# A third score bank, with projections, turned maxima and routing sums placed in the maxima's bank pairs

**Profile.** How to read it: one execution, slowest core, us unless ns; L and a number is a source line. 1 busy time by engine, 2 the same in 40 slices (tenths; PEclk the granted TensorE clock), 3 DMA queues, 4 the chain that set the end, 5 groups by cost and what they waited for, 6 DMA issues and landing times.

```text
span 561.9 us, 13118 instructions
## 1 busy us (share of the span) xinstructions
PE 482.3 (86%) x4823; PEld 282.7 (50%) x4823; DVE 420.0 (75%) x861; ACT 343.4 (61%) x648; POOL 269.2 (48%) x471
## 2 busy tenths in 40 slices
PE   1989997668787897998698897989999999898897
PEld 1446663223333443343244443447999999644454
DVE  4888748998979978879999866774756656786552
ACT  4556664035757575567456865666666666775873
POOL 3796752425736547546456988850200000066760
PEclk9999999555979997899899998999999999999999
DMA  8899997734424336226225557964644432456651
GB/s 262 281 230 259 311 297 268 240 95 141 117 65 138 93 111 176 86 74 176 86 60 162 177 182 256 318 168 103 149 132 108 111 95 68 131 167 221 198 171 38
DMA packets 97958, 91.62 MB, mean 163 GB/s; under 512 B 30855, under 2 KB 88967, under 8 KB 97887
## 3 DMA queue, kind: packets, MB, share of 16 engines
q1 hardware_dynamic: 88856, 72.56, 43.3%
q0 software_dynamic: 5152, 14.53, 8.7%
q10 hardware_dynamic: 3888, 3.70, 2.1%
HBM read 43.92 MB, written 40.50 MB: 150 GB/s over the span
## 4 chain that ended last, share of the span: by engine, by line
PE 60%; DVE 21%; ACT 8%; issue 4%; DMA 3%; POOL 3%; SPq 0%; DVEq 0%; ACTq 0%; POOLq 0%
PE ps L1485 11%; PE ps L1596 9%; DVE mx L1066 9%; PE ps L1351 9%; PE ps L1465 7%; PE ps L1586 6%; ACT pr_all L963 6%; PE ps L1513 4%; PE ps L1587 3%; DVE mx L1061 3%; PE ps L1388 2%; PE ps L1495 2%; PE ps L1382 2%; PE ps L1460 1%; ACT ysb L899 1%
## 5 line engine op out<-in xcount | busy, mean ns | idle before, releaser
L963 ACT ACTIVATE pr_all<-ps 128x512 f32<-128x512 f32 x320 | 177.5, 597 | 93.7 <-PE ps L1465 91.5
L1066 DVE TENSOR_REDUCE mx<-ps 128x2 f32<-128x768 f32 (+1 forms) x192 | 157.3, 863 | 16.4 <-PE ps L1388 14.7
L1465 PE MATMUL ps<-qs,ks 64*128 64x512 f16 (+3 forms) x512 | 109.2, 319 | 20.2 <-ACT pr_all L963 17.2
L775 POOL TENSOR_SCALAR_AFFINE_SELECT pr_all<-pr_all 128x256 f32<-128x256 f32 (+1 forms) x168 | 70.7, 449 | 91.1 <-ACT pr_all L963 90.5
L1485 PE MATMUL ps<-pr_all,vt 128*17 128x512 f32 (+1 forms) x992 | 82.6, 452 | 0.2 <-DVE yqp L1115 0.2
L1388 PE MATMUL ps<-ks,qs 64*128 64x384 f16 (+3 forms) x512 | 80.9, 334 | 0.0
L1382 PE MATMUL ps<-step,pick 64*128 64x128 bf16 (+1 forms) x640 | 59.1, 223 | 24.0 <-DVE mx L1066 19.3
L1465 PEld LDWEIGHTS ps<-qs,ks 64*128 64x128 f16 x512 | 35.7, 98 | 58.8 <-ACT pr_all L963 41.4
L814 POOL DMA_INDIRECT w_low<-sorted_results,pos x16 | 15.3, 959 | 98.5 <-ACT pr_all L963 96.1
L1382 PEld LDWEIGHTS ps<-step,pick 64*128 64x128 bf16 x640 | 30.3, 98 | 61.1 <-DVE mx L1066 35.1
L1596 PE MATMUL ps<-vt,pr_all 128*128 x312 | 57.5, 273 | 0.9 <-DVE pr_all L1266 0.7
(11 more groups left out here) (222 smaller groups left out, 914.5 us busy)
## 6 DMA issues: line engine op xcount, KB each, us to landing
qs<-q_parts SPq DMA_DIRECT2D x64, 100.0 KB
ks<-k_parts SPq DMA_DIRECT2D x64, 96.0 KB
sorted_rows<-ecmp POOLq DMA_DIRECT2D x10, 512.0 KB, 5.7
sorted_results<-pr_all SPq DMA_DIRECT2D x39, 128.0 KB, 1.9
k_parts<-pr_all SPq DMA_DIRECT2D x16, 256.0 KB, 2.7
q_parts<-pr_all SPq DMA_DIRECT2D x16, 256.0 KB, 2.6
w_h<-in_L_ffn_W_dram SPq DMA_DIRECT2D x16, 256.0 KB, 3.9
w_l<-in_L_ffn_W_dram SPq DMA_DIRECT2D x16, 256.0 KB, 3.2
```

The source lines that it names most:

```text
L775: pool.affine_select(out=v, in_=v, compare_op=ALU.is_ge, fill=0.0, base=0, pattern=[[0, blocks], [1, P]], channel_multiplier=-1).then_inc( ...
L963: act.activation(dst, src, ACT.Exp, scale=SCORE).then_inc(exp_made, 1)
L1066: last = dve.tensor_reduce(mx[:, n1 % 2, :, 2 * g + c, t], ps[:, 2 * (u % 2):2 * (u % 2) + 2, c0:c0 + w], AX, ALU.max)
L1465: last = pe.matmul(dst[:, c0:c0 + w], ks[rows, p, 2 * g + i, t * P:(t + 1) * P], qs[rows, p, 2 * g + i, t * P:S], start=not masked, stop=T ...
```

**Old kernel.**

| what | before |
|---|---|
| time, median of 3 runs | 563.33 us (561.94 to 563.72) |
| profiled execution, its own time | 563.7 us |
| its span in the profile | 561.9 us |
| TensorE matmuls busy | 482.3 us (86%) |
| VectorE busy | 420.0 us (75%) |
| ScalarE busy | 343.4 us (61%) |
| chain that ended last | TensorE 60%, VectorE 21%, ScalarE 8% |

**Task.**

```python
xn = layernorm(x)                                  # x: 8 rows x 512 tokens x 256
k, q, v = split(xn @ W_kqv + b_kqv)                # 16 heads of 16
attn = softmax(q @ k.T / 4 + slopes * tril(j - i), masked where j > i)
y = (attn @ v) @ W_proj + b_proj
probs = softmax(xn @ Wg)                           # 4096 tokens, 8 experts
sel = the 512 best tokens of each expert           # top_k per expert
tok2exp = likeliest selecting expert, else likeliest expert
ffn = probs[tok2exp] * (gelu(xn @ W1[e]) @ W2[e])  # e = tok2exp
out = x + y + ffn
```

**Modification.** Scores of rows 0 to 6 take banks 4, 5 and 7 in turn. Turned maxima, the projections of rows 0 to 5 in pairs, and the routing sums take a turn in the maxima's bank pairs, among the units; a list made at build time gives each its place, and each waits for what was two places before it. The search's totals and the turned chances use the value bank 6, between a value copy and the next value product. The slots of search, projections and residuals move accordingly.

```diff
 V_LAST = SLOTS_ROW * (B - 1)
-LAST_BANKS = (4, 5, 0, 1)
-
-STEPS = [(0, u) for u in (1, 6, 12, 18, 24, 29, 34)] + [(n, u) for n in (1, 2) for u in (2, 8, 14, 20)]
+SCORE_BANKS = (4, 5, 7)
+LAST_BANKS = (0, 1, 5, 4)
+assert V_LAST % len(SCORE_BANKS) == 1
+
+STEPS = [(1, 6), (6, 10), (10, 14), (15, 20), (20, 24), (25, 30)] \
+    + [(a + SLOTS_ROW, b + SLOTS_ROW) for a, b in ((-5, 0), (0, 4), (5, 10), (15, 20), (20, 24), (25, 30))] \
+    + [(a + 2 * SLOTS_ROW, b + 2 * SLOTS_ROW) for a, b in ((-5, 0), (0, 4), (5, 10))]
 at_slot = lambda n, u: (n + u // SLOTS_ROW, u % SLOTS_ROW // NSJ, u % NSJ)
-COUNT_AT = {at_slot(n, u): it for it, (n, u) in enumerate(STEPS)}
-TOTAL_AT = {at_slot(n, u + (5 if n else 4)): it for it, (n, u) in enumerate(STEPS)}
-TAKE_AT = {at_slot(n, u + (6 if n else 5)): it for it, (n, u) in enumerate(STEPS)}
+COUNT_AT = {at_slot(0, a): it for it, (a, _) in enumerate(STEPS)}
+TOTAL_AT = {at_slot(0, b): it for it, (_, b) in enumerate(STEPS)}
+TAKE_AT = TOTAL_AT
+TOTALS_BY = lambda v: len([1 for _, b in STEPS if b <= v])
 assert 2 * len(STEPS) == BITS
...
 
-PROJECT = {(2, 1): 0, (2, 5): 1, (3, 3): 2, (3, 6): 3}
-RESIDUAL = {(2, 2): 0, (2, 6): 1, (3, 4): 2, (3, 7): 3}
+PROJECT = {(2, 2): 0, (2, 3): 1, (3, 1): 2, (3, 2): 3}
+RESIDUAL = {(2, 3): 0, (2, 4): 1, (3, 2): 2, (3, 3): 3}
 PROJECT_LAST = {(1, 8): 0, (2, 1): 1, (2, 4): 2, (2, 8): 3}
 RESIDUAL_LAST = {(1, 9): 0, (2, 2): 1, (2, 5): 2, (2, 9): 3}
-PROJECT_ROUTED = {(2, 5): 0, (2, 9): 1, (3, 3): 2, (3, 6): 3}
-RESIDUAL_ROUTED = {(2, 6): 0, (3, 0): 1, (3, 4): 2, (3, 7): 3}
+PROJECT_ROUTED = {(2, 8): 0, (2, 9): 1, (3, 1): 2, (3, 2): 3}
+RESIDUAL_ROUTED = {(2, 9): 0, (3, 0): 1, (3, 2): 2, (3, 3): 3}
 W_AT = (0, 512, 1024, 896)
...
             GROUPS - 3: (4, 6, 6, 11, 14, 13),
-            GROUPS - 2: (3, 5, 5, 9, 0, 0)}.get(y, (5, 7, 7, 10, 13, 13) if y % 2 else (6, 8, 8, 11, 0, 0))
+            GROUPS - 2: (3, 5, 5, 9, 0, 0)}.get(y, (5, 7, 7, 11, 14, 14) if y % 2 else (6, 8, 8, 11, 0, 0))
         if y == G_SPLIT - 1:
...
 ADD_MOE_AT = {at_slot(SPLIT, 2 * t + 15): t for t in range(NT)}
-RES_BY = lambda n, u: TB * (n - 1) + len([1 for g, k in RESIDUAL if NSJ * g + k < u]) if n else 0
+MARKS_AT = {(ROUTED, 0, 8): 1, (ROUTED, 2, 2): 2}
+
+
+def pairs_in_turn():
+    turn = [("unit", u) for u in range(NU * NG)]
+    for n in range(B - 1):
+        places = PROJECT_ROUTED if n == ROUTED else PROJECT
+        for u in range(SLOTS_ROW):
+            at_ = u // NSJ, u % NSJ
+            turn += [("unit", NU * NG + m) for m in UNITS_AT(n, u)]
+            if u == TURN:
+                turn.append(("turned", n + 1))
+            if (n, *at_) == (ROUTED, 0, 0):
+                turn.append(("limits", 1))
+            if (n, *at_) == (ROUTED, 0, 4):
+                turn.append(("over", 1))
+            if (n, *at_) in MARKS_AT:
+                turn.append(("marks", MARKS_AT[(n, *at_)]))
+            if n and at_ in places and places[at_] % 2 == 0:
+                turn.append(("sum", 2 * (n - 1) + places[at_] // 2))
+    return turn
+
+
+IN_TURN = pairs_in_turn()
+PLACE_OF = {item: i for i, item in enumerate(IN_TURN)}
 
...
             if v < V_LAST:
-                return bank[4 + v % 2]
+                return bank[SCORE_BANKS[v % len(SCORE_BANKS)]]
             return bank[LAST_BANKS[(v - V_LAST) % len(LAST_BANKS)]]
+
+        def pair_of(kind, i):
+            p = 2 * (PLACE_OF[kind, i] % 2)
+            return ps[:, p:p + 2, :]
+
+        def sum_bank(n, t):
+            return bank[7][:, 0:E] if n == B - 2 else pair_of("sum", 2 * n + t // 2)[:, t % 2, 0:E]
+
+        def turned_max(n1):
+            return pair_of("turned", n1)[0:HALF, 0, 0:P] if n1 else bank[7][0:HALF, 256:256 + P]
 
...
                     last = dve.tensor_reduce(mx[:, n1 % 2, :, 2 * g:2 * g + 2, 1],
-                                             ps[:, 2 * (u % 2):2 * (u % 2) + 2, :].rearrange("p e (c n) -> p e c n", c=2),
+                                             pair_of("unit", u).rearrange("p e (c n) -> p e c n", c=2),
                                              AX, ALU.max)
...
                     w = P * (t + 1)
-                    last = dve.tensor_reduce(mx[:, n1 % 2, :, 2 * g + c, t], ps[:, 2 * (u % 2):2 * (u % 2) + 2, c0:c0 + w],
-                                             AX, ALU.max)
+                    last = dve.tensor_reduce(mx[:, n1 % 2, :, 2 * g + c, t], pair_of("unit", u)[:, :, c0:c0 + w], AX, ALU.max)
                     c0 += w
...
                     dve.wait_ge(c_in[(n1 - 1) % 2], 64 * ((n1 - 1) // 2 + 1))
-                v = bank[7][0:HALF, 256:256 + P]
+                v = turned_max(n1)
                 mark(dve.tensor_scalar(cc[:, 0, :], v, -1.0 / SHIFT, None, ALU.mult))
...
                 dve.wait_ge(prt_made, 1)
-                mark(dve.tensor_copy(prt, bank[7][:, 0:256]))
+                mark(dve.tensor_copy(prt, bank[6][:, 0:256]))
 
...
                 dve.wait_ge(tot_made, it + 1)
-                mark(dve.tensor_scalar(acc[:, :], bank[7][:, 384:387], float(CAP), None, ALU.is_ge, ALU.add, accum_out=met[:, :]))
+                mark(dve.tensor_scalar(acc[:, :], bank[6][:, 384:387], float(CAP), None, ALU.is_ge, ALU.add, accum_out=met[:, :]))
                 dve.sem_inc(tot_read, 1)
...
                 fl = lambda a_: a_[:, :, :].rearrange("p e t -> p (e t)")
-                mark(dve.tensor_tensor_scan(fl(dst), fl(seg), bank[7][:, 256:512], 0.0, ALU.mult, ALU.add))
+                counts = pair_of("marks", k)[:, 0]
+                mark(dve.tensor_tensor_scan(fl(dst), fl(seg), counts[:, 256:512], 0.0, ALU.mult, ALU.add))
                 mark(dve.tensor_copy(r8[:, 2, :], dst[:, :, NT - 1]))
-                TT(dst[:, :, :], bank[7][:, 0:256].rearrange("p (e t) -> p e t", e=X), dst[:, :, :], ALU.add)
+                TT(dst[:, :, :], counts[:, 0:256].rearrange("p (e t) -> p e t", e=X), dst[:, :, :], ALU.add)
                 dve.sem_inc(marks_read, 1)
...
                 dve.wait_ge(prt_made, 2)
-                mark(dve.tensor_copy(thr8[:, :], bank[7][:, 0:P].rearrange("p (e a) -> p e a", e=X)[:, :, 0]))
+                mark(dve.tensor_copy(thr8[:, :], pair_of("limits", 1)[:, 0, 0:P].rearrange("p (e a) -> p e a", e=X)[:, :, 0]))
                 TT(gtb[:, :, :], pr[:, :, :], e8(thr8), ALU.is_gt)
...
                 dve.wait_ge(tot_made, BITS // 2 + 1)
-                mark(dve.tensor_scalar(r8[:, 0, :], bank[7][:, 384:384 + X], -1.0, float(CAP), ALU.mult, ALU.add))
+                mark(dve.tensor_scalar(r8[:, 0, :], pair_of("over", 1)[:, 0, 0:X], -1.0, float(CAP), ALU.mult, ALU.add))
                 dve.sem_inc(rt_dve, 1)
...
                         if n > 0 and (g, k) in places:
-                            residual(n - 1, places[g, k], bank[7][:, 0:E])
+                            residual(n - 1, places[g, k], sum_bank(n - 1, places[g, k]))
                         if (n, g, k) in ADD_MOE_AT:
...
 
+            def wait_for_pair(kind, i):
+                if PLACE_OF[kind, i] < 2:
+                    return
+                last_kind, j = IN_TURN[PLACE_OF[kind, i] - 2]
+                if last_kind == "unit":
+                    pe.wait_ge(max_made, j + 1)
+                elif last_kind == "turned":
+                    pe.wait_ge(c_made, j + 1)
+                elif last_kind == "sum":
+                    pe.wait_ge(xadd_made, 2 * (j + 1))
+                elif last_kind == "limits":
+                    pe.wait_ge(cnt_made, BITS // 2 + 1)
+                elif last_kind == "over":
+                    pe.wait_ge(rt_dve, 1)
+                else:
+                    pe.wait_ge(marks_read, j)
+
             def max_unit(n1, g, k):
                 u = NU * (NG * n1 + g) + k
-                p1 = n1 % 2
+                p1, both = n1 % 2, pair_of("unit", u)
                 if k == 0:
                     pe.wait_ge(grp_in[p1][g], 64 * (n1 // 2 + 1))
-                after(pe, max_made, u - 1)
+                wait_for_pair("unit", u)
                 ends = [P * (t + 1) for _, t in UNITS[k]]
...
                     for e in range(2):
-                        dst = bank[2 * (u % 2) + e][:, total - step * len(ends):total].rearrange("p (a n) -> p a n", n=step)
+                        dst = both[:, e, total - step * len(ends):total].rearrange("p (a n) -> p a n", n=step)
                         c0 = step - P + HALF * h
...
                     for e in range(2):
-                        last = pe.matmul(bank[2 * (u % 2) + e][:, c0:c0 + w], qs[own_half(e), p1, 2 * g + i, P * t:P * (t + 1)],
+                        last = pe.matmul(both[:, e, c0:c0 + w], qs[own_half(e), p1, 2 * g + i, P * t:P * (t + 1)],
                                          ks[own_half(e), p1, 2 * g + i, 0:w], start=False, stop=True, skip_group_check=True)
...
                     pe.wait_ge(ob_made, WORK - 2 + v % 2)
-                if v < V_LAST + 2:
-                    after(pe, exp_made, v - 1)
+                if v < V_LAST:
```

(63 more changed lines are left out.)

**Estimate beforehand.** Neither TensorE nor VectorE was taken as full; their waits on each other and TensorE's on exponentials set the time. 563.3 - 11.5 - 3.2 + 7 = 555.6 us, predicted as 556 us, range 545 to 567.

**Effect.** The edit cost 3.0% of the run time.

The changed kernel takes 579.57 us (median of 4 runs, 578.91 to 579.79) against 563.53 us for the kernel before (median of 4): a ratio of 1.0304, 95% interval 1.0256 to 1.0352. It is slower by 16 us; the forecast was 556 us, range 545 to 567. The span of the profiled execution grows from 561.9 to 578.0 us.

A forecast was written before the change was run, and what follows sets the result against it.

The forecast's parts named there:

- Step 1: Rows 0 to 6: a third score bank removes most of 17.2 us of score waits for exponentials; two thirds, 11.5 us, gained.
- Step 2: Maxima's bank pairs: 23 added items each hold a pair 1.55 us, about 0.3 us uncovered, adding 7 us.
- Step 3: Search totals in the value bank: their 3.2 us wait for the turned maximum gained; added waits with value copies small.
- Step 4: Each of 23 turns in the maxima's pairs dries VectorE about 1 us: 23 against 17 us, about 569 us; slower 0.24.

**Why the prediction was wrong.**

**The main cause of the 16 us is the four routing sums in the maxima's bank pairs.** With two score banks in row 3, the kernel took 577.6 us with these sums in the pairs and 566.8 us with them back in bank 7, 10.9 us less; row 3 fell from 56.8 to 47.1 us (47.0 before the change). With two score banks in all rows the same move gave 8.9 us, and row 3 took 49.4 us. Such a sum holds one of two pairs until VectorE has come to it in its own order and worked it off. In the changed kernel's timeline one sum of marks is made at 266.6 us, VectorE is done with it at 270.2 us, and the next unit of probe scores stands for 2.71 us, with the scores behind it on TensorE. Then VectorE has no unit to reduce, and the two engines take turns instead of overlapping.

**Step 1, what the third score bank gives: wrong.** The forecast took two thirds of the 17.2 us that scores waited for exponentials, 11.5 us. The waits did vanish, but no gain shows in the time. With two banks again and all else as changed the kernel took 1.0242 of before instead of 1.0304; with the routing sums out of the way it took 1.0083 with two banks and 1.0079 with three in most rows. By the intervals of the last two, a gain of some 3 us could still hide there (an estimate), not 11.5 us. TensorE, no longer held by ScalarE, met VectorE's reductions, residuals and totals instead: with the routing sums in bank 7, three banks saved 8.9 us of waits for exponentials and added 10.9 us of waits for VectorE. In the changed kernel VectorE's idle time for unmade units, the number to watch, rose from 24.4 to 45.7 us.

**Step 2, what an item in the pairs costs: mis-sized, and spread wrongly.** The forecast let every one of the 23 items hold its pair for 1.55 us, one projection and one residual, of which 0.3 us stayed uncovered, 7 us in all. But a projection item is a pair, two projections and two residuals, and VectorE can reduce a unit between them. In the changed kernel one holds its banks from 244.93 to 249.42 us, and the unit behind it waits 0.85 us:

```profile
244.93 1.13 PE L1573 MATMUL ps<-wp,yqp 128*128 128x256 f32 x4 [0.29 <-DVE mx L1105]
...
246.31 1.13 PE L1573 MATMUL ps<-wp,yqp 128*128 128x256 f32 x4
...
249.01 0.41 DVE L1160 TENSOR_TENSOR xr<-ps,xr 128x256 f32<-128x256 f32 x1
...
249.48 0.29 PE L1438 MATMUL ps<-step,pick 64*128 64x128 bf16 x4 [0.85 <-DVE xr L1160]
```

The routing sums hold a pair about as long: the sums of marks 3.6 and 4.8 us, the limits 4.6 us. What differs is what TensorE can do meanwhile. Two projections of 1.13 us, a unit and scores fill most of the one hold; a sum of marks is two matmuls that end 0.4 to 0.6 us after they begin, and behind it one unit and its scores are soon done. So the units waited 0.3 to 1.1 us for residuals, 6.9 us in ten waits, but 1.86, 2.71 and 2.42 us for three of the four routing sums; no wait is listed for the fourth. The four sums together cost 8.9 to 10.9 us, 2.2 to 2.7 us each on average, where the forecast had 0.3 us. For the limits' sum part of this is in the release: VectorE read it with one copy that ended at 257.66 us, but released the pair only after two more operations, at 258.57 us. With the routing sums and the search back in bank 7 and two score banks throughout, the kernel took 1.0044 of before (1.0010 to 1.0077), so what is then left of the change, the projections, turned maxima and turned chances in their new places, costs about 0.4% on balance.

**Step 3, the search in the value bank: its 3.2 us gain was counted, its waits were held small.** The forecast said that the totals leave the value bank's rivals behind; they left bank 7's, and moved to the value bank. The one 3.2 us wait went, but the totals now wait for the scaling of the values (7.5 us in three) and for the counts (2.6 us), and value turns for the totals (3.3 us). Row 0, which holds six totals (seven before) at shorter distances, grew from 38.6 to 43.9 us. With the search back in bank 7 it ended at 152.2 us, as before the change. Profiles of other kernels with the search in the value bank put the cost in row 0 between 2.7 and 5.4 us; how much rows 1 and 2 give back, and what the search's place is worth in the kernel's time, stays open.

**Step 4, the way to the other side: the kind was right, the size not.** The forecast named the case in which the turns leave VectorE dry, about 1 us for each of 23, 569 us. The runs show that mechanism: VectorE's idle time for units grew by 21.3 us. That this is close to 23 us is luck, as the four routing sums alone make 8.9 us of such idle time (44.5 us with two score banks in row 3, 35.6 us with the sums back in bank 7 as well), 2.2 us each and not 1 us. The case also set 17 us of score waits against it, which were not earned, and left out two things. One is the clock, whose cost is within that of the routing sums: in row 3 the granted clock fell from 0.93 to 0.82. The kernel before has one stretch there at 0.50, TensorE's lower level of 1.2 GHz, from 276 to 282 us; the changed kernel has three, 258 to 264, 272 to 274 and 285 to 294 us, which began during a wait of 1.86 us or within about 2 us after waits of 2.71 and 2.43 us. With the routing sums back in bank 7 row 3 had 0.86 to 0.93. The other is row 4, 5.3 us longer, in which one cast on VectorE alone takes 3.2 us longer.

**What to carry to other kernels.**

A wait that disappears is worth only what the next wait in the chain leaves of it: before crediting it, ask what the freed engine meets next and how busy that is. Of two buffers that keep two engines overlapped, lend none to an item whose reader is slow or late in its own order; price such an item by the time from its writing to its release, less what the writing engine can do meanwhile, and not by its instructions. Where one turn list serves many kinds of items, price each kind for itself.

**What was not expected of the hardware.**

The cast of 128x5 numbers took 0.17 us before, and 3.38 us in the changed kernel and in the one with the search put back; in two runs it took 0.40 and 0.41 us. In the changed kernel it begins at 319.69 us and ends at 323.07 us, and GpSimd's four additions in SBUF run from 320.28 to 323.03 us. VectorE's next reduction begins only then, TensorE's next unit waits 3.88 us, and from 324.5 to 332 us the granted clock is 0.50. The cast began during GpSimd's work just ahead of these additions. In the two runs with 0.40 and 0.41 us it began after the first addition had, and lay wholly beside the row of them:

```profile
318.48 2.77 POOL L796 TENSOR_TENSOR xr<-xr,xb 128x256 f32<-128x256 f32 x4
...
318.83 0.41 DVE L1288 CAST codes<-r 128x5 int32<-128x5 f32 x1
```

So the cast's length goes with where it falls beside GpSimd's work; that GpSimd holds it up is read from the overlap and was not tried by itself. The Trainium skill, "SBUF — State Buffer", section "Who interferes with whom", says that a copy or cast on VectorE, if its operands meet the conditions, can take the port pair that it shares with GpSimd, and that whichever issues first has the pair for the whole instruction while the other is blocked. The trace agrees with it in the end of the cast, 0.04 us after the end of the additions; but that wait ran past four additions and not one instruction, and the cast that fell inside such a row took 0.41 us.

Row 4 as a whole took 39.3 to 39.4 us in the three kernels with two score banks there, all with the cast at 0.17 us, 41.0 and 41.2 us in the two with 0.40 and 0.41 us, and 42.6 and 43.6 us in the two with 3.38 us; the last four have three score banks in row 4. The third bank thus goes together with a longer cast and a longer row 4, and no run parts the two.
